# A mixture-of-experts kernel on one core: the routing weights are turned by VectorE instead of TensorE, and small transfers are spread over two queues

### Which function is being tuned?

```python
h = einsum('bct,bcd->bdt', x, w[conditions])          # 32 x 32 x 256
logits = h @ gate_w.T                                  # 1024 x 64
topv, topi = top_k(logits, 8)
W = zeros((N, 64)).at[arange(N)[:, None], topi].set(softmax(topv))
gu = einsum('nh,eih->nei', h, gu_w)
gate, up = gu[..., :64], gu[..., 64:]
inter_w = silu(gate) * up * W[:, :, None]
out = einsum('nei,ehi->nh', inter_w, dp_w)
sh_inter = silu(h @ sh_gate_w.T) * (h @ sh_up_w.T)
out = out + sigmoid(h @ sh_gate1_w.T) * (sh_inter @ sh_down_w.T)
return x + out.reshape(32, 32, 256)
```

### What was edited?

VectorE transposes the routing weights in 32x32 blocks, one instruction for each half, behind the gate products of units 1 and 3; TensorE's transposes and ScalarE's copies of them out of PSUM are gone. The table in DRAM has 96 rows instead of 65 (the padding is set to zero once), and its columns stand in another order inside a half, which GpSimd's multiplies undo in how they read and write. Each half is stored in four quarters, two from SyncE's queue and two from ScalarE's. ScalarE also issues the loads of the router weights and of the shared down weights and the store of piece 3. The first load of x waits for the issue of the gather. SyncE loads the weights of pair 1, half 0, ahead of storing half 1, and GpSimd's multiplies for the shared expert move to the last but one turn of its loop.

```diff
--- before.py
+++ after.py
@@ -41,7 +41,7 @@
     AX = mybir.AxisListType
 
 
-    routing_dram = nc.dram_tensor("routing_dram", (EXPERTS + 1, TOKENS), f32, kind="Internal").ap()
+    routing_dram = nc.dram_tensor("routing_dram", (96, TOKENS), f32, kind="Internal").ap()
 
 
     PIECES = [(0, 0, slice(0, HALF)), (0, 1, slice(0, HALF)), (1, 0, slice(HALF, TOKENS)),
@@ -95,9 +95,9 @@
         small = sb("small", [128, 2, 4 * TOP + 4])
         denom = sb("denom", [128, 2, 8])
         recip = sb("recip", [128, 2, 8])
-        route = sb("route", [128, BLOCKS, EXPERTS + 1])
+        route = sb("route", [128, BLOCKS, 96])
+        route_u = sb("route_u", [128, 2, 3, 128])
         logit_t = sb("logit_t", [LOGITS, HALF])
-        route_t = sb("route_t", [EXPERTS + 1, TOKENS])
         ident = sb("ident", [128, 128])
         warm = sb("warm", [128, 128])
 
@@ -154,9 +154,9 @@
         shifted_ready = sem("shifted_ready")
         exp_ready = sem("exp_ready")
         route_ready = sem("route_ready")
-        route_t_ps_ready = sem("route_t_ps_ready")
-        route_t_ready = sem("route_t_ready")
-        route_out = sem("route_out")
+        route_pad = sem("route_pad")
+        route_turned = sem("route_turned")
+        route_out = [sem(f"route_out{h}") for h in range(2)]
         gu_hi_ready = sem("gu_hi_ready")
         gu_ready = sem("gu_ready")
         dp_hi_ready = sem("dp_hi_ready")
@@ -199,10 +199,15 @@
             return copy(out, turned[rows, :, g, :].rearrange("c d g q -> c g q d"))
 
 
+        def turned_quarter(half, q):
+
+            at = slice(half * HALF + 128 * q, half * HALF + 128 * q + 128)
+            return (routing_dram[:, at].rearrange("(g e) x -> e g x", g=3),
+                    route_u[32 * q:32 * q + 32, half, :, :])
+
         @block.sync
         def _(sp):
             sp.dma_start(itok_sb[:, :], itok).then_inc(itok_in, 16)
-            sp.dma_start(rw_raw[:, :, :], router_w.rearrange("(k p) e -> p k e", p=128)).then_inc(rw_in, 16)
 
             def load_x(part):
                 g = PLACED[part]
@@ -223,8 +228,8 @@
                 sp.dma_start(xt_sb[:, :, n], x_t[:, n].rearrange("(k p) n -> p k n", p=128)).then_inc(xt_in[half], 16)
 
             load_xt(0)
+            sp.wait_ge(gather_issued, 1)
             load_x(0)
-            sp.wait_ge(gather_issued, 1)
             load_x(1)
             load_x(2)
             sp.wait_ge(x_in[1], 16)
@@ -233,7 +238,6 @@
             sp.dma_start(sh_gu_raw[:, :], sh_gu_w).then_inc(sh_gu_in, 16)
             load_dp(0, 0)
             load_dp(1, 1)
-            sp.dma_start(sh_dp_raw[:, :], sh_dp_w).then_inc(sh_dp_in, 16)
             sp.wait_ge(gu_ready, 1)
             load_gu(2, 0)
             sp.wait_ge(gu_ready, 2)
@@ -242,9 +246,9 @@
             load_dp(2, 0)
 
             def store_route(half):
-                n = slice(half * HALF, (half + 1) * HALF)
-                sp.wait_ge(route_t_ready, half + 1)
-                sp.dma_start(routing_dram[:, n], route_t[:, n]).then_inc(route_out, 16)
+                sp.wait_ge(route_turned, half + 1)
+                for q in range(2):
+                    sp.dma_start(*turned_quarter(half, q)).then_inc(route_out[half], 16)
 
             def load_route(p, s, n, arrived):
 
@@ -255,11 +259,11 @@
 
             halves = [slice(0, HALF), slice(HALF, TOKENS)]
             store_route(0)
-            sp.wait_ge(route_out, 16)
+            sp.wait_ge(route_out[0], 64)
             load_route(0, 0, halves[0], route_first_in[0][0])
+            load_route(1, 1, halves[0], route_first_in[1][0])
             store_route(1)
-            load_route(1, 1, halves[0], route_first_in[1][0])
-            sp.wait_ge(route_out, 32)
+            sp.wait_ge(route_out[1], 64)
             load_route(0, 0, halves[1], route_first_in[0][1])
             load_route(1, 1, halves[1], route_first_in[1][1])
             sp.dma_start(sh_route_bc[:, :], routing_dram[EXPERTS:EXPERTS + 1, :].to_broadcast([INNER, TOKENS])
@@ -298,7 +302,7 @@
             refill_dp(last, 0)
             refill_route(last, 1)
 
-            for n, (half, k, cols) in enumerate(PIECES[:-1]):
+            for n, (half, k, cols) in enumerate(PIECES[:3]):
                 sp.wait_ge(out_ready, n + 1)
                 sp.dma_start(out_t[k * 128:k * 128 + 128, cols], out_sb[:, k, cols]).then_inc(stored, 16)
             sp.wait_ge(stored, 16 * len(PIECES))
@@ -311,6 +315,7 @@
             pool.wait_ge(ident_step, 1)
             pool.affine_select(out=ident[:, :], in_=ident[:, :], compare_op=ALU.not_equal, fill=1.0,
                                base=0, pattern=[[-1, 128]], channel_multiplier=1).then_inc(ident_step, 1)
+            pool.memset(route[:, :, EXPERTS + 1:], 0.0).then_inc(route_pad, 1)
             pool.wait_ge(table_row_ready, 1)
             pool.indirect_dma_start(
                 out=gathered[:, :], out_offset=None, in_=cond_w,
@@ -326,25 +331,33 @@
                     pool.wait_ge(route_first_in[s][half], 32)
                 elif half == 0:
                     pool.wait_ge(route_in[s], i * 32)
-                pool.tensor_tensor(inter[:, j, :], inter[:, j, :],
-                                   route_bc[:, s, half * HALF:(half + 1) * HALF], ALU.mult
-                                   ).then_inc(weighted, 1)
+                value = inter[:, j, :].rearrange("p (b q t) -> p b q t", b=4, q=4)
+                pool.tensor_tensor(value, value,
+                                   route_bc[:, s, half * HALF:(half + 1) * HALF].rearrange(
+                                       "p (q b t) -> p b q t", b=4, q=4), ALU.mult).then_inc(weighted, 1)
 
             for j in range(SLOTS):
                 weight(0, j, True)
-            pool.wait_ge(sh_route_in, 16)
-            for half in range(2):
-                pool.wait_ge(sh_gated, half + 1)
-                pool.tensor_tensor(sh_inter[:, half, :], sh_inter[:, half, :],
-                                   sh_route_bc[:, half * HALF:(half + 1) * HALF], ALU.mult
-                                   ).then_inc(sh_weighted, 1)
-            with pool.Fori(1, PAIRS // 2) as i:
+            with pool.Fori(1, PAIRS // 2 - 2) as i:
                 for j in range(SLOTS):
                     weight(i, j, False)
+            pool.wait_ge(sh_route_in, 16)
+            for j in range(SLOTS):
+                weight(PAIRS // 2 - 2, j, False)
+                if j % 2 == 1:
+                    half = j // 2
+                    pool.wait_ge(sh_gated, half + 1)
+                    value = sh_inter[:, half, :].rearrange("p (b q t) -> p b q t", b=4, q=4)
+                    pool.tensor_tensor(value, value,
+                                       sh_route_bc[:, half * HALF:(half + 1) * HALF].rearrange(
+                                           "p (q b t) -> p b q t", b=4, q=4), ALU.mult).then_inc(sh_weighted, 1)
+            for j in range(SLOTS):
+                weight(PAIRS // 2 - 1, j, False)
 
 
         @block.scalar
         def _(act):
+            act.dma_start(rw_raw[:, :, :], router_w.rearrange("(k p) e -> p k e", p=128)).then_inc(rw_in, 16)
             act.wait_ge(rw_in, 16)
             act.activation(rw_hi[:, :, :], rw_raw[:, :, :], ACT.Copy).then_inc(rw_hi_ready, 1)
             act.wait_ge(diag_zero, 1)
@@ -396,10 +409,11 @@
                 act.wait_ge(logit_t_ps_ready, 1)
                 act.activation(logit_t[:, :], acc[0:LOGITS, 1, :], ACT.Copy).then_inc(logit_t_ready, 1)
 
-            def route_t_copy(half):
-                act.wait_ge(route_t_ps_ready, half + 1)
-                act.activation(route_t[:, half * HALF:(half + 1) * HALF], acc[0:EXPERTS + 1, half, :], ACT.Copy
-                               ).then_inc(route_t_ready, 1)
+            def store_route(half):
+
+                act.wait_ge(route_turned, half + 1)
+                for q in range(2, 4):
+                    act.dma_start(*turned_quarter(half, q)).then_inc(route_out[half], 16)
 
             def router_exp(half):
 
@@ -437,12 +451,13 @@
             router_exp(0)
             silu(0, 0, True)
             silu(0, 1, True)
-            route_t_copy(0)
+            act.dma_start(sh_dp_raw[:, :], sh_dp_w).then_inc(sh_dp_in, 16)
             split_gu(1, 0, False)
+            store_route(0)
             silu(0, 2, True)
             router_exp(1)
             silu(0, 3, True)
-            route_t_copy(1)
+            store_route(1)
             shared_silu(0)
             shared_silu(1)
             shared_split_dp()
@@ -474,9 +489,10 @@
             for j in range(SLOTS - LAG, SLOTS):
                 inter_split(PAIRS // 2 - 1, j, False)
 
-            half, k, cols = PIECES[-1]
-            act.wait_ge(out_ready, len(PIECES))
-            act.dma_start(out_t[k * 128:k * 128 + 128, cols], out_sb[:, k, cols]).then_inc(stored, 16)
+            for n in (3, 4):
+                half, k, cols = PIECES[n]
+                act.wait_ge(out_ready, n + 1)
```

(21 more changed lines are left out.)

### Where does the old version spend its time?

The page is one execution under the profiler, slowest core; times in us unless marked ns, Lnnn a source line. Parts: engine busy times, 40 slices in busy tenths (PEclk is TensorE's granted clock), DMA queues, the critical chain, the costliest instruction groups (busy, mean ns, idle before and its releaser), DMA issues.

```text
span 284.8 us, 4492 instructions
## 1 busy us (share of the span) xinstructions
PE 280.5 (98%) x1276; PEld 233.8 (82%) x1276; DVE 168.8 (59%) x265; ACT 112.3 (39%) x221; POOL 109.1 (38%) x75
## 2 busy tenths in 40 slices
PE   8999999999999999999999999999999999999995
PEld 8888888888888888888888888888888888888884
DVE  1798655666655456665545566655545666555674
ACT  2868542344444222444432234444322344443340
POOL 2001395443343344433433444334334443343340
PEclk9999999999999999999999999999999999999999
DMA  5731595444333444543333544423434443332203
GB/s 149 247 94 59 164 287 159 129 129 124 92 95 94 110 129 129 129 109 100 88 108 110 129 129 129 115 86 105 99 110 129 129 129 106 98 98 66 74 0 147
DMA packets 17984, 33.55 MB, mean 118 GB/s; under 512 B 2778, under 2 KB 8410, under 8 KB 17980
## 3 DMA queue, kind: packets, MB, share of 16 engines
q1 hardware_dynamic: 17788, 33.24, 41.7%
q0 software_dynamic: 48, 0.13, 0.2%
q10 hardware_dynamic: 144, 0.13, 0.1%
HBM read 32.18 MB, written 1.31 MB: 118 GB/s over the span
## 4 chain that ended last, share of the span: by engine, by line
PE 96%; DMA 2%; DVE 1%; issue 0%; POOLq 0%; DVEq 0%
PE gate_ps L682 11%; PE gate_ps L681 11%; PE gate_ps L680 11%; PE up_ps L682 10%; PE up_ps L680 10%; PE up_ps L681 10%; PE acc L682 10%; PE acc L681 10%; PE acc L680 10%; PE acc L694 1%; DMA gathered<-in_cond_w,table_row 1%; DMA itok_sb<-in_itok 1%; PE acc L714 0%; PE acc L787 0%; PE acc L786 0%
## 5 line engine op out<-in xcount | busy, mean ns | idle before, releaser
L329 POOL TENSOR_TENSOR inter<-inter,route_bc 128x512 f32<-128x512 f32 x64 | 104.1, 1630 | 162.6 <-DVE inter L533 134.9
L539 DVE TENSOR_TENSOR inter_lo<-inter,inter_hi 128x512 fp32r<-128x512 f32 x64 | 75.1, 1177 | 0.2
L371 ACT ACTIVATE dp_hi<-dp_raw 128x256 fp32r<-128x256 f32 x32 | 13.2, 417 | 150.6 <-PE acc L682 150.6
L524 DVE TENSOR_TENSOR dp_lo<-dp_raw,dp_hi 128x256 fp32r<-128x256 f32 x32 | 14.3, 448 | 92.0 <-ACT dp_hi L371 92.0
L680 PE MATMUL gate_ps<-h_hi,gu_hi 128*128 128x512 f32 x128 | 49.9, 390 | 0.0
L680 PE MATMUL up_ps<-h_hi,gu_hi 128*128 128x512 f32 x128 | 49.9, 390 | 0.0
L533 DVE TENSOR_TENSOR inter<-silu_sb,up_ps 128x512 f32<-128x512 f32 x64 | 44.0, 687 | 9.9 <-ACT silu_sb L378 5.4
L682 PE MATMUL gate_ps<-h_hi,gu_lo 128*128 128x512 f32 x128 | 49.8, 389 | 0.0
L681 PE MATMUL gate_ps<-h_lo,gu_hi 128*128 128x512 f32 x128 | 49.8, 389 | 0.0
L682 PE MATMUL up_ps<-h_hi,gu_lo 128*128 128x512 f32 x128 | 49.8, 389 | 0.0
L681 PE MATMUL up_ps<-h_lo,gu_hi 128*128 128x512 f32 x128 | 49.8, 389 | 0.0
(11 more groups left out here) (100 smaller groups left out, 205.4 us busy)
## 6 DMA issues: line engine op xcount, KB each, us to landing
route_bc<-routing_dram SPq DMA_DIRECT2D x60, 256.0 KB, 3.9
gu_raw<-in_gu_w SPq DMA_DIRECT2D x32, 256.0 KB, 3.9
dp_raw<-in_dp_w SPq DMA_DIRECT2D x32, 128.0 KB, 2.0
xt_sb<-in_x_t SPq DMA_DIRECT2D x2, 512.0 KB, 5.5
route_bc<-routing_dram SPq DMA_DIRECT2D x8, 128.0 KB, 2.9
out_t<-out_sb SPq DMA_DIRECT2D x3, 256.0 KB, 2.0
x_sb<-in_x SPq DMA_DIRECT2D x2, 256.0 KB, 3.8
x_sb<-in_x SPq DMA_DIRECT2D x1, 512.0 KB, 4.2
```

What stands on the lines that cost most here:

```text
L329: pool.tensor_tensor(inter[:, j, :], inter[:, j, :], route_bc[:, s, half * HALF:(half + 1) * HALF], ALU.mult).then_inc(weighted, 1)
L371: act.activation(dp_hi[:, s, :], dp_raw[:, s, :], ACT.Copy).then_inc(dp_hi_ready, 1)
L524: dve.tensor_tensor(dp_lo[:, s, :], dp_raw[:, s, :], dp_hi[:, s, :].bitcast(f32), ALU.subtract).then_inc(dp_ready, 1)
L539: dve.tensor_tensor(inter_lo[:, j, :], inter[:, j, :], inter_hi[:, j, :].bitcast(f32), ALU.subtract).then_inc(inter_ready, 1)
```

### What were the times without the change?

| | |
|---|---|
| median of 3 runs | 286.68 us (286.6 to 286.95) |
| the profiled execution | 286.66 us, span 284.8 us |
| PE busy | 280.5 us (98%) |
| DVE busy | 168.8 us (59%) |
| ACT busy | 112.3 us (39%) |
| POOL busy | 109.1 us (38%) |
| granted TensorE clock | 1.0 of full speed |
| share of the chain that ended last | PE 96%, DMA 2%, DVE 1% |

### What did the forecast say?

From 12.4 us on, TensorE's matmuls were taken as the bound. Sum: 286.68 - 0.88 (transposes) + 0.7 (stop at the shared projection) - 0.2 (earlier gather) = 286.3 us, between 285.6 and 287.0.

### Did it help?

Run time stayed within half a per cent, up by 0.36%.

| | before | after |
|---|---|---|
| median | 286.64 us (286.44 to 286.98, 8 runs) | 287.67 us (287.63 to 288.04, 8 runs) |
| the profiled execution | 286.66 us, span 284.8 us | 288.04 us, span 286.5 us |
| PE busy | 280.5 us (98%) | 280.3 us (98%) |
| chain that ended last | PE 96%, DMA 2%, DVE 1% | PE 92%, DMA 3%, ACT 1%, DVE 1% |

The ratio is 1.0036, 95% interval 1.0026 to 1.0046: the change makes the kernel 1.03 us slower. The profiled execution after is the longest of its eight, 0.37 us above their median, so its stage times are a few tenths of a microsecond more than the typical loss.

The account below looks back on a forecast made before the run.

Parts of the forecast that it names:

- a load of x held back behind the gather's issue: At the start, the first load of x moves behind the gather, which heads the chain; estimated 0.2 us won.
- The way to the slower side that the prediction named: x lands behind the diagonal blocks, stores hold ScalarE over 0.37 us each: 1.3 us more, 287.6 us; slower had 0.11.
- Less traffic beside the gather: At the start, the gather, 3.24 us from its issue, has less traffic beside it; estimated 0.2 us won.
- The transposes taken from TensorE: Two sets of four transposes of the routing weights leave TensorE's chain, 0.44 us each: -0.88 us.
- The stop at the shared projection: TensorE stands still about 0.7 us before the projection's second half, as unit 3's gate product ends near 28.0 us.
- ScalarE's two stores: Ahead of unit 2's silu, ScalarE issues two stores at 0.37 us each; the silu starts near 22.8, not 22.48.
- Standing in line for VectorE's transpose: ScalarE must wait for the transpose, until about 22.0 us, before issuing its stores ahead of unit 2's silu.
- VectorE's transpose ahead of the router's second shift: On VectorE, the first transpose, estimated at 0.65 us, delays the router's second shift to about 24.4 us.
- the multiplies on GpSimd stay off the path: GpSimd's moved multiplies have slack and lie off the chain, so they add nothing to the sum.
- the last stores leave from ScalarE as before: At the kernel's end, the last stores still leave from ScalarE, off the chain, adding nothing to the sum.
- The transpose of 384 columns: On VectorE, estimated at 0.65 us from 0.45 us for 256 columns.

### Why was the prediction wrong?

The forecast was 286.3 us, between 285.6 and 287.0 us; the kernel took 287.67 us against 286.64 us before.

**The main cause: a load of x held back behind the gather's issue, put in the sum with the wrong sign.** The prediction gave 0.2 us of gain to moving the first load of x (256 KB) behind the issue of the gather, because the gather headed the chain and would have less traffic beside it. Measured, that move alone in the kernel before made it 1.00 us slower (287.58 against 286.58 us), and undoing it alone in the changed kernel made that 1.13 us faster (286.54 against 287.67 us). That is the whole loss of 1.03 us. DMA in stretches of 1 us shows what happened. First the kernel before (stretch us: length, busy PE, PEld, DVE, ACT, POOL with instructions, granted clock, DMA share, GB/s):

```profile
4.00:5.00 1.00, 1.00 (x7) 1.00 (x6) 0.00 (x0) 0.00 (x0) 0.92 (x1) 1.00 1.06 348
5.00:6.00 1.00, 1.00 (x7) 1.00 (x7) 0.00 (x0) 0.00 (x0) 0.35 (x2) 1.00 0.82 273
```

and after:

```profile
4.00:5.00 1.00, 1.00 (x7) 1.00 (x6) 0.00 (x0) 0.00 (x0) 0.81 (x1) 1.00 0.31 119
5.00:6.00 1.00, 1.00 (x7) 1.00 (x7) 0.00 (x0) 0.00 (x0) 0.47 (x2) 1.00 0.00 0
```

From 5 to 6 us the DMA engines went from 82% busy to idle. All three loads of x (256, 256 and 512 KB) were still to come. The third was issued at 5.8 us before and at 6.43 us after, behind one more issue on SyncE's queue, and it also took longer (KB, us from issue to landing; before, then after):

```profile
x_sb<-in_x SPq DMA_DIRECT2D x1, 512.0 KB, 4.2
x_sb<-in_x SPq DMA_DIRECT2D x1, 512.0 KB, 5.1
```

So it landed at 11.49 us instead of about 10.0 us. TensorE, which before ran its 32 matmuls on x in one go from 8.59 us and needed the third load from about 10.5 us (half of their 3.81 us), stopped in the middle of them until 11.63 us. What the prediction overlooked is that a load held back delays the loads queued behind it: it weighed the first load of x against the gather and not the third, which feeds the last 16 of the 32 matmuls.

The way to the slower side that the prediction named, 287.6 us, comes close to the measured time, and both its parts came true in kind: x was late, and the stores held ScalarE longer than 0.37 us each. But it had the first load of x land behind the diagonal blocks (the gathered matrices that these matmuls multiply x by). After the change that load landed at about 8.5 us, 3.0 us from its issue at 5.50 us, ahead of the first matmul on x at 9.03 us. So the nearness of its number is in part luck.

Less traffic beside the gather did not decide, and no gain from it can be shown. The gather took 3.24 us before and 3.6 us after the change; with only the load of x moved it took 3.0 us, and with that load put back into the changed kernel 2.9 us, one execution each. With the router weights put back on SyncE's queue, and x still held back, the matmuls on x started at 8.40 instead of 9.03 us and then waited 1.06 instead of 0.57 us for x; the time was no better, 287.99 us. The Trainium skill, page "DMA: Bandwidth & Descriptors", section "Issuing engines are not separate DMA queues", says that loads issued from different engines share the same 16 DMA engines and that spreading them saves only the issuing time; the runs agree, since the third load of x landed at 11.49 us with the router weights on ScalarE's queue and at 11.36 us with them on SyncE's.

**The transposes taken from TensorE: right in kind, 0.13 us too large.** The prediction took 0.44 us for each set from the chain of waits, 0.88 us in all. Between the gate product of unit 1 and the shared projection TensorE took 8.99 us before and 8.24 us after: 0.75 us. The two sets of transposes lie in this stretch.

**The stop at the shared projection: right in place and mechanism, too small.** The prediction let TensorE stand 0.7 us before the second half of the shared projection, for the gate product of unit 3 (VectorE's product of silu and up values for the fourth pass over a pair of experts and half of the tokens). That half should have begun at 28.50 us (27.14, and the 1.36 us that the second half itself took before); it began at 29.61 us, 1.11 us late, and ran 0.13 us longer than before, its first matmul 0.50 us instead of 0.39 us. The term mis-sized was ScalarE's two stores, counted at 0.37 us each, 0.74 us together. ScalarE's part of the chain of waits after shows them behind VectorE's transpose (start us, us, what):

```profile
22.50 0.58 DVE route_u L610
...
23.10 0.39 ACTq L416
...
23.52 0.64 ACTq L416
...
24.25 0.60 ACT silu_sb L391
...
28.86 0.70 DVE inter L549
...
29.61 0.50 PE gate_ps L706
```

They took 0.39 and 0.64 us, and the silu of unit 2 started 1.15 us after the first of them, 0.41 us later than counted: the whole difference between a stop of 1.11 and of 0.7 us. Standing in line for VectorE's transpose cost that silu nothing: with ScalarE's stores gone it started 0.19 us after TensorE went on to the up matmuls of its unit; in the changed kernel they began at 23.06 us, so it would have been due at about 23.25 us, and the transpose had ended at 23.07 us. With the load of x put back and all the stores issued by SyncE TensorE's wait was 0.25 us, against 1.14 us with only that load put back, and the time 286.05 against 286.54 us. The remaining quarter of a microsecond goes with VectorE's transpose ahead of the router's second shift, for which the exponential waited 0.31 us there; that part was read from the trace and not taken away by itself.

So with only the first load of x put back the change is a draw in time, 286.54 against 286.58 us, and a small loss for the engines. Against the kernel before, its profiled execution starts the first gate product 0.21 us earlier and gains 0.81 us where the transposes were; the shared projection's second half begins 1.19 us later than this and takes 0.14 us more. Together TensorE is 0.31 us behind at the first product of the next unit (29.86 against 29.55 us). The span is 0.2 us longer (medians 285.0 and 284.8 us), and the time beyond the span is 0.27 us shorter, which hides it. That last term was in no forecast, and its cause stays open: it is about 1.55 us in the changed kernel and in the one with only x put back, and 1.80 us in the kernel before and in the three other variants, two of which are the changed kernel with a few DMA issues moved from ScalarE's queue to SyncE's.

**Right:** the multiplies on GpSimd stay off the path. After the change no matmul waits for GpSimd, and TensorE's only waits are the ones at the start and the one for the gate product of unit 3. The prediction said that the last stores leave from ScalarE as before; before, only the very last one did, and the store of piece 3 moved there. It shows no cost: the span ends 2.5 us before and 2.4 us after the change behind VectorE's last result. None of these moves was taken away by itself.

### What carries over to other kernels?

Before a load is held back so that another may go first, follow every load queued behind it to its consumer: idle DMA engines lose their bytes for good, and the transfer that pays may be two places down the queue. A DMA issued from an engine that also computes costs it the issues, in order, and the wait for the data where they come later than its own next work; put it on SyncE where that engine has a deadline, even if SyncE then issues one after the other. Work taken from the busiest engine counts only up to the next result that this engine waits for.

### What did the runs show of the hardware?

Issuing a store of one quarter (48 KB, from 32 partitions) mostly took 0.33 to 0.45 us, near the 0.37 us of the last store, but not always: for half 0, the second store of each queue's pair took 0.64 us or more. With only x put back, where SyncE and ScalarE issued two each at the same moment, the pair took 1.19 us on each queue for half 0 and 0.81 and 0.87 us for half 1. With all four on SyncE they took 2.03 us for half 0, 0.51 us each in the mean:

```profile
21.79 2.03 SPq L251 DMA_DIRECT2D routing_dram<-route_u  x4
```

For half 0 the sharing had all four issued 0.84 us sooner, and held ScalarE for 1.19 us. The transpose of 384 columns took 0.57 us on VectorE, where 0.65 us had been estimated from the 0.45 us of 256 columns. A load of ScalarE's tables took 1.28 us (24.87 to 26.15 us after the change). The Trainium skill, page "ScalarE: Activation LUTs", section "What ACT_TABLE_LOAD costs", gives about 1283 ns for the load, which agrees, and a drain of about 1380 ns besides, which this trace does not show: the activation ahead ended at 24.85 us, and 1.31 us later the next one ran.
